# Cross attention, routing and experts in one block, with the shared outputs in halves between routing steps

**Profile.** One profiled execution on the slowest core, in us unless ns is written; L12 is line 12 of the kernel. 1 busy time (PEld: TensorE's weight loads), 2 busy tenths in 40 slices (PEclk: granted clock), 3 DMA queues, 4 the chain that ended last, 5 costly groups with the idle time before them and its releaser, 6 DMA issues. The chain is left out here.

```text
span 933.1 us, 15873 instructions
## 1 busy us (share of the span) xinstructions
PE 877.2 (94%) x5624; PEld 788.5 (85%) x5624; DVE 626.1 (67%) x1312; ACT 538.2 (58%) x1268; POOL 353.1 (38%) x258
## 2 busy tenths in 40 slices
PE   6899999999999999798998789999999999999993
PEld 6899999999999999687877677888888888888883
DVE  5656565646564646565765546888887887888886
ACT  5655555555565646325564646666656565666554
POOL 2722222222222212030154315574757575757431
PEclk9999999999999999999998799999999999999997
DMA  6300000000000000230000030212112020200002
GB/s 231 111 2 23 1 22 0 22 0 22 0 22 0 11 0 13 65 129 1 1 1 6 8 103 28 89 28 83 61 51 87 29 92 24 87 23 23 24 1 90
DMA packets 16828, 37.71 MB, mean 40 GB/s; under 512 B 2576, under 2 KB 7312, under 8 KB 15632
## 3 DMA queue, kind: packets, MB, share of 16 engines
q1 hardware_dynamic: 16144, 35.03, 10.9%
q0 software_dynamic: 640, 2.10, 0.7%
HBM read 34.50 MB, written 2.62 MB: 40 GB/s over the span
## 5 line engine op out<-in xcount | busy, mean ns | idle before, releaser
L242 POOL TENSOR_TENSOR att_probs<-att_probs,att_share 128x512 f32<-128x512 f32 x64 | 66.4, 1039 | 193.6 <-DVE att_share L528 193.6
L432 ACT ACTIVATE att_probs<-att_score,att_bias 128x128 f32<-128x128 f32 x256 | 90.7, 381 | 41.4 <-DVE att_bias L519 41.2
L1648 POOL TENSOR_TENSOR all_xT_lo<-moe_inner,all_xT_lo 128x512 fp32r<-128x512 f32 x64 | 82.5, 1290 | 83.2 <-ACT all_xT_lo L1834 80.6
L1640 POOL TENSOR_TENSOR all_xT_hi<-moe_xe,all_xT_hi 128x1024 fp32r<-128x1024 f32 x31 | 74.4, 2401 | 63.4 <-ACT all_xT_hi L1788 62.6
L565 DVE SCALAR_TENSOR_TENSOR att_OT_lo<-att_mix,att_bv,att_OT_hi 128x512 fp32r<-128x512 f32 x64 | 45.8, 750 | 58.1 <-ACT att_OT_hi L470 58.1
L1834 ACT ACTIVATE all_xT_lo<-moe_inner 128x512 fp32r<-128x512 f32 x64 | 40.3, 629 | 76.1 <-DVE moe_inner L1905 76.1
L470 ACT ACTIVATE att_OT_hi<-att_mix,att_bv 128x512 fp32r<-128x512 f32 x64 | 43.6, 704 | 66.1 <-PE att_mix L50 66.1
L48 PE MATMUL att_proj<-att_xT_hi,att_Wq_hi 128*128 128x256 f32 x256 | 74.9, 293 | 0.5
L48 PE MATMUL att_acc<-att_Wo_hi,att_OT_hi 128*128 128x256 f32 x256 | 73.0, 285 | 1.6 <-DVE att_OT_lo L565 1.6
L50 PE MATMUL att_proj<-att_xT_hi,att_Wq_lo 128*128 128x256 f32 x256 | 72.2, 282 | 0.0
L49 PE MATMUL att_proj<-att_xT_lo,att_Wq_hi 128*128 128x256 f32 x256 | 72.1, 282 | 0.0
(11 more groups left out here) (287 smaller groups left out, 2856.8 us busy)
## 6 DMA issues: line engine op xcount, KB each, us to landing
all_stage<-in_expert_w SPq DMA_DIRECT2D x8, 1152.0 KB, 5.1
moe_spread<-soft_dram SPq DMA_DIRECT2D x64, 128.0 KB
all_scale<-in_expert_scale SPq DMA_DIRECT2D x8, 320.0 KB, 5.5
att_xT<-in_xT SPq DMA_DIRECT2D x8, 256.0 KB, 3.1
att_stage<-in_Wq SPq DMA_DIRECT2D x4, 512.0 KB, 5.1
att_stage<-in_Wo SPq DMA_DIRECT2D x4, 512.0 KB, 4.6
att_x_tok<-in_x_tok POOLq DMA_DIRECT2D x8, 256.0 KB, 3.1
out<-all_r SPq DMA_DIRECT2D x4, 512.0 KB, 3.0
```

The source lines that it names most:

```text
L242: pool.tensor_tensor(p3, p3, each, ALU.mult).then_inc(prob_ready, 1)
L432: ins = act.activation(p_[:, c], score[b][:, c], ACT.Exp, bias=bias[b][:, h:h + 1], scale=SCALE, accum_out=m_[:, h:h + 1])
L1640: pool.tensor_tensor(xe[u % 2].lo[:, :], xe32[:, :], xe[u % 2].hi[:, :].bitcast(F32), ALU.subtract).then_inc(xe_lo, 1)
L1648: pool.tensor_tensor(innerT[u % 2].lo[at], inner[at], innerT[u % 2].hi[at].bitcast(F32), ALU.subtract).then_inc(inner_lo, 1)
```

**Timings so far.**

| | before |
|---|---|
| median of 3 runs | 936.45 us (934.12 to 937.34) |
| profiled execution | 934.76 us, its span 933.1 us |
| PE busy | 877.2 us (94%) |
| PEld busy | 788.5 us (85%) |
| DVE busy | 626.1 us (67%) |
| ACT busy | 538.2 us (58%) |
| POOL busy | 353.1 us (38%) |

**Reference program.**

```python
x = _layernorm(x + attn(x))            # 16 query heads, 4 key heads of 128
x = _layernorm(x + xattn(x, ctx))      # scores summed over the batch, group norm, gate, output product
x = _layernorm(x + ffn(x))

# ffn, T = 2048 tokens
scores = softmax(x @ gate_weight.T)                    # 64 routed slots
topk_w, topk_idx = top_k(scores, 6)
flat = zeros(T, 64).add(topk)[:, inv_mapping]          # (T, 8 experts, 8 ranks)
scalar = flat.sum(-1)                                  # weight of an expert
soft = softmax(where(flat == 0, -1e9, flat))           # shares within an expert
def expert(..., w):                                    # 8 of them
    xe = x + w @ muW.T
    return fused_linear(silu(fused_linear(xe, gate)) * fused_linear(xe, up), down)
y = einsum("fth,tf->th", experts, scalar)
sh = silu(x @ sh_gate.T) * (x @ sh_up.T) @ sh_down.T   # the shared expert
return y + sh
```

**Modification.** The functions `cross_and_route` and `experts` become one function with one block, `cross_route_experts`; the experts' helpers are handed to it by `experts(...)`. Buffers of the cross stage and of routing are used again for the experts: `W1` is `Wroute`, the spread shares lie in `innerT`, all eight banks are shared.

On TensorE `shared_out` is cut in two halves, the second half of a chunk comes behind `soft_out` of that chunk, the two taking turns on `y_bank[1]` for all four chunks, and the first unit of the experts with the inputs of the next two stands among the last shared products. The filler products at the start of the experts (`keep_busy`) and the barrier between the two blocks are gone.

```diff
+            def shared_out(c, i):
+                if i == 0:
+                    pe.wait_ge(inner_lo, SI * (c + 1))
+                    pe.wait_ge(turned2_lo, 2 * CHUNKS)
+                else:
+                    pe.wait_ge(softT_lo, GROUPS * (c + 1))
+                if c:
+                    pe.wait_ge(share_added, 2 * (c - 1) + i + 1)
...
             def soft_out(c):
                 pe.wait_ge(soft2_ready, c + 1)
-                if c == CHUNKS - 1:
-                    pe.wait_ge(inner_ready, SI * CHUNKS - 1)
-                elif c == CHUNKS - 2:
-                    pe.wait_ge(softT_lo, GROUPS * c)
+                if c == 0:
+                    pe.wait_ge(turned2_lo, 2 * CHUNKS)
                 else:
-                    pe.wait_ge(share_added, 2 * (c + 1))
+                    pe.wait_ge(share_added, 2 * c)
...
             logits(0)
             shared_in(0, 1)
+            logits(1)
+            shared_in(0, 2)
+            turn_kept(0)
+            shared_in(1, 0)
+            flat(0)
             turn_x2(CHUNKS - 1)
-            shared_in(0, 2)
-            logits(1)
-            shared_in(1, 0)
-            turn_kept(0)
             shared_in(1, 1)
-            flat(0)
-            shared_out(0)
             logits(2)
+            turn_kept(1)
+            shared_in(1, 2)
             soft_out(0)
-            shared_in(1, 2)
-            turn_kept(1)
+            flat(1)
             shared_in(2, 0)
-            flat(1)
-            shared_out(1)
+            shared_out(0, 0)
             logits(3)
+            turn_kept(2)
+            shared_in(2, 1)
+            shared_out(0, 1)
+            flat(2)
             soft_out(1)
-            shared_in(2, 1)
-            turn_kept(2)
             shared_in(2, 2)
-            flat(2)
             shared_in(3, 0)
+            turn_kept(3)
+            shared_out(1, 0)
+            shared_in(3, 1)
+            shared_out(1, 1)
+            pe.wait_ge(expert_ready, 1)
+            pe.wait_ge(inner_ready, SI * CHUNKS - 1)
+            inputs(0, 0, 0, 0)
+            flat(3)
+            inputs(0, 0, 1, 0)
             soft_out(2)
-            shared_in(3, 1)
-            turn_kept(3)
             shared_in(3, 2)
-            flat(3)
-            shared_out(2)
+            shared_out(2, 0)
+            low_rank(0, 0, 0)
+            inputs(0, 1, 0, 0)
+            shared_out(2, 1)
+            pe.wait_ge(inner_ready, SI * CHUNKS)
+            gate_up(0, 0, 0, True, (0,))
+            inputs(0, 1, 1, 0)
             soft_out(3)
-            shared_out(3)
+            gate_up(0, 0, 0, True, (1,))
+            inputs(0, 2, 0, 0)
+            pe.wait_ge(masked_ready2, CHUNKS)
+            gate_up(0, 0, 0, True, (2,))
+            shared_out(3, 0)
+            low_rank(0, 1, 0)
+            inputs(0, 2, 1, 0)
+            shared_out(3, 1)
+            pe.wait_ge(share_added, 2 * CHUNKS)
+            rest()
```

The programs of ScalarE and VectorE for this stretch are written out again in an order that goes with this one. GpSimd prepares the first expert's weights ahead of its remainders for the shared expert:

```diff
-            for c in range(CHUNKS - 2):
-                whole_x2(c)
-            for u in range(CHUNKS * SI):
+            first_expert(0)
+            whole_x2(0)
+            first_expert(1)
+            whole_x2(1)
+            for n in range(2, 8):
+                first_expert(n)
+            low_inner(0)
+            whole_x2(2)
+            for u in range(1, 4):
                 low_inner(u)
-                if u in (1, 2):
-                    whole_x2(CHUNKS - 3 + u)
-                if 2 <= u < 10:
-                    first_expert(u - 2)
+            whole_x2(3)
+            for u in range(4, CHUNKS * SI):
+                low_inner(u)
```

```diff
-                    if j == 1:
+                    if j == 1 and not weights:
                         for what in step_units(j, last):
-                            if weights:
-                                pe.wait_ge(w_lo, j + 5)
                             projects(what)
...
                     if j == 2 and not last:
                         pe.wait_ge(xT_lo, g + 2)
+                    if j == 0 and weights:
+                        pe.wait_ge(w_lo, 6)
+                        for what in step_units(1, last):
+                            projects(what)
...
-            with act.Fori(0, TURNS - 1) as g:
+            turn(0, False, True)
+            with act.Fori(1, TURNS - 1) as g:
                 turn(g, False)
```

More of the change, by code:

```diff
@@ L143, in self_attention @@
         pool_chunks = [n for n, c in enumerate(chunks) if c[2] == "pool"]
-        TURNED_FIRST = (0,)
+        turned_first = lambda j, first: j == 0 or first and j == 1
         AFTER = {4: 4, 6: 5}
@@ L441, in _, with turn @@
                 exps(0, 0, b)
-            def turn(g, last):
+            def turn(g, last, first=False):
                 n = 0
+                if first:
+                    for what in step_units(0, last):
+                        n += 1
+                        unit_part(what, g, n)
                 for j in range(KV):
@@ L448, in high_p @@
                         act.activation(PT[b].hi[:, :], mix[b][:, :], ACT.Copy).then_inc(pt_hi, 1)
-                    if j in TURNED_FIRST:
+                    if turned_first(j, first):
                         for b in range(PAIR):
@@ L455, in turn @@
                             exps(g, j + 1, b)
-                        if j != 1 and j not in TURNED_FIRST:
+                        if j > 1:
                             high_p(b)
-                    for what in step_units(j, last):
-                        n += 1
-                        unit_part(what, g, n)
+                    if not (first and j == 1):
+                        for what in step_units(1 if first and j == 0 else j, last):
+                            n += 1
+                            unit_part(what, g, n)
                     if j == 1:
@@ L464, in turn @@
                             high_x(g + 1)
-                        for b in range(PAIR):
-                            high_p(b)
+                        if not first:
+                            for b in range(PAIR):
+                                high_p(b)
                     for b in range(PAIR):
@@ L545, in turn @@
                             maxima(g, j + 1, b)
-                    if j in TURNED_FIRST:
+                    if turned_first(j, first):
                         for b in range(PAIR):
                             low_p(g, j, b)
+                    if first and j == 0:
+                        for what in step_units(0, last):
+                            n += 1
+                            unit_part(what, g, n)
                     for b in range(PAIR):
@@ L559, in turn @@
                             low_x(g + 1)
-                        for b in range(PAIR):
-                            low_p(g, j, b)
+                        if not first:
+                            for b in range(PAIR):
+                                low_p(g, j, b)
                     for b in range(PAIR):
@@ L583, in turn @@
                 dve.wait_ge(kept_ready, 2 * g + 2)
-            with dve.Fori(0, TURNS - 1) as g:
+            turn(0, False, True)
+            with dve.Fori(1, TURNS - 1) as g:
                 turn(g, False)
@@ L693, in cross_and_route @@
         silu = [ctxT0[:, n * CT:(n + 1) * CT] for n in range(2)]
-        inner = [m.sb(f"inner{n}", CT) for n in range(2)]
+        inner_both = m.sb("inner", 2 * CT)
+        inner = [inner_both[:, n * CT:(n + 1) * CT] for n in range(2)]
         innerT = [[m.split(f"inner{n}_{k}", CT) for k in range(SI)] for n in range(2)]
@@ L776, in cross_and_route @@
         rest3 = rest[:, :].rearrange("p (t e) -> p t e", t=TT)
+        spread = [mixing[:, :]] + [part[:, :].bitcast(F32) for part in (innerT[0][1].hi, innerT[0][1].lo, innerT[0][2].hi)]
+        moe = experts(m, bank, a, r, stats, xT, xT32, softT, share_of, soft_dram, stage, scale, W0, Wroute, dq0, W,
+                      ctxT0, inner_both, spread, innerT[0][0].hi, (mv, std, rstd, shift), soft_stored, expert_in)
         block = m.ctx.enter_context(nc.Block())
@@ L794, in _, with store_shares @@
             load_weights(sp, a, 0, stage, scale, expert_in)
+            sp.wait_ge(expert_ready, 1)
+            load_weights(sp, a, 1, stage, scale, expert_in)
             by_parity = soft_dram.rearrange("(f two k) t -> two f k t", two=GROUPS, k=F)
-            for c in range(CHUNKS):
+            load_spread, rest = moe.sync(sp)
+            def store_shares(c):
                 for n in range(GROUPS):
@@ L799, in _, with first_spread @@
                     sp.dma_start(by_parity[n, :, :, c * CT:(c + 1) * CT], softT32[:, n * CT:(n + 1) * CT]).then_inc(soft_stored, 16)
-                if c == CHUNKS - 2:
-                    sp.wait_ge(expert_ready, 1)
-                    load_weights(sp, a, 1, stage, scale, expert_in)
+            def first_spread(c):
+                sp.wait_ge(soft_stored, 16 * GROUPS * (c + 1))
+                if c:
+                    sp.wait_ge(share_y, 2 * (CHUNKS - 1))
+                load_spread(0, c)
+            store_shares(0)
```

(206 more changed lines are left out.)

908 lines of the change are left out of this document (449 added, 459 removed).

**Predicted.** TensorE was taken to bound the kernel; 936.5 less 11 us around the experts' start and 1.5 us for the first attention turn gave 924 us, between 915 and 934 us in 8 cases of 10.

**After the run.** Faster: a run takes 2.7% less time than it did.

The change makes the kernel faster: 909.3 us median (908.88 to 911.5) against 935.3 us for the kernel before, a ratio of 0.9726 (95% interval 0.9705 to 0.9746), 26.0 us less. The profiled execution after took 908.88 us, its span is 907.2 us.

A forecast was written before the change was run, and what follows sets the result against it.

The forecast's parts named there:

- The first attention turn: Two query projections move before the wait for the next probabilities; 1.5 us of the 3.0 us TensorE lacks in 20 to 40 us.
- TensorE bounds the kernel: From 580 us on TensorE's rows are full and every block waits for it.
- that it idles only around the change: TensorE's exceptions are the stretches where the change acts; in 500 to 580 us it is busy for 69.2 of 80 us.
- At most this can be won: ... 19 us: In 500 to 580 us: 10.8 us idle, 5.3 us of fillers and 3 us counted for the clock.
- I count on 11 us: Share of the 19 us expected around routing and the experts' start, since a pressed order on one bank leaves waits.
- The 2.4 us at the change of blocks and the fillers: First product behind the change of blocks waits 2.4 us; fillers bridging the experts' serial start take 5.3 us; both are dropped.
- The clock as a gain of its own: In 500 to 540 us the two slices lack 6.0 us by the clock, partly coinciding with idle time; 3 us counted.
- The turns on the shared bank as the danger: Bank turns and GpSimd's first-expert preparation stall VectorE, TensorE idles as before, its clock falls again: 940 us; slower 0.10.

**Why the prediction was wrong, and where it was right.**

The forecast was 924 us (915 to 934), faster; measured were 909.3. The direction held, and so did the mechanism in the main; the size did not: 12.5 us expected, 26.0 measured.

*The main cause.* The part that the gain hangs on most is running the experts' first unit among the last shared products. With only that undone, in the same single block and without fillers, the kernel took 924.56 us, 15.3 us more than the kernel after; up to 1.8 us of that may be a fall of the clock ahead of the moved work. It is the price of taking this part out of the new order, and not the cost of the serial start in the kernel before, which by its trace was 9.9 us beyond the unit's own products; the parts lean on each other. The first attention turn is worth 2.7 us by the medians (912.03 us with it alone put back). The 8.0 us that are left of the 26.0 go to all the rest together: the new order of routing and of the shared outputs, GpSimd's new order, and the barrier and the fillers that are gone. This remainder was not measured as one part, and no run separates its members. What was measured is that the largest wait was a matter of order: in the kernel before, moving VectorE's second add of a shared output ahead of the next chunk's choice of experts, for two chunks, took the kernel from 934.79 to 927.97 us.

*TensorE bounds the kernel: right; that it idles only around the change: not quite.* The span fell by 25.9 us, and TensorE's own account gives all of it: 14.5 us less idle, 5.3 us of fillers gone, 6.1 us of faster products. But it idles elsewhere too, for 9.1 of 80 us between 360 and 440 us in the kernel before, and of its 55.9 us of idle time 41.4 are left.

*"At most this can be won: ... 19 us": wrong, the first of the two steps that failed.* The attention turn aside, 23.3 us were won (26.0 less 2.7), 4.3 us more than this bound. The sum took TensorE's idle time from 500 us on (10.8 us). But the stretch begins before: between 480 and 500 us TensorE was idle for another 5.0 us, and the longest single wait for the adds, 4.4 us, ends at 498.2 us. The window of the kernel before:

```profile
480.00:500.00 20.00, 15.04 (x94) 12.71 (x93) 13.71 (x45) 6.68 (x12) 11.02 (x10) 0.88 0.00 0
```

The prediction named that wait by its cause and left it out of the windows it added up. It also counted 3 us for the clock, where the shared expert's first products alone (gate and up) kept TensorE busy for 5.6 us less after (41.3 us before, 35.7 after). With both corrected the bound is 10.8 + 5.0 + 5.3 + 5.6 = 26.7 us.

*"I count on 11 us": wrong, the second step that failed, and the larger one.* It took 11 of 19 because a pressed order leaves waits. Of the 12.3 us by which 11 fell short of the 23.3, 8.0 lie between the 11 and its own bound of 19. The waits that were to eat the rest, from the turns on the shared bank, did not come. Of the corrected 26.7 us, 23.3 were won. VectorE and ScalarE, about half busy before, had room: from 500 to 520 us VectorE went from 9.9 to 15.4 us of work, and TensorE lacked only 0.4 us.

*The 2.4 us at the change of blocks and the fillers: right that they go, but they are not the point.* A run without barrier and without fillers, but with the first unit in series, took 15.3 us more than the kernel after. The unit's chain of sums and copies left TensorE idle, and the clock fell to 0.83 from 540 to 560 us.

*The clock as a gain of its own: wrong as a separate term.* With fillers in the three waits for the shares the clock stayed at 1.00 behind the first of them, and the kernel before gained only about 1.3 us (ratio 0.9986, 0.9971 to 1.0001, so 2.7 us at most). TensorE waited instead for ScalarE's copy of the chosen weights, 3.4 us instead of 0.2. In the kernel after no wait for that copy is left, which fits that the faster products count there; no run tests this by itself.

*The turns on the shared bank as the danger: did not come true.* All four chunks take turns on it after, and between 430 and 580 us TensorE waits nowhere for shares and shared outputs to change places on it: its 1.6 us on this bank come ahead of the first shares, from transposed tokens still there, and 0.8 us ahead of the experts' second unit, from the last shared output. The Trainium skill, Perfetto Trace Analysis, section Optimizing Tensor Performance, Matmuls, advises to rotate independent groups of matmuls through different banks, so that emptying one overlaps with the next. The traces bear out the purpose: where no other products stood between the last turns, TensorE waited for them 1.8 and 0.9 us; where the experts' products stood there, one bank was enough.

*Why the order costs so much.* In the kernel before the share transposes could have gone at 493.8 us, when their values were ready. They went at 498.2, because VectorE did the next chunk's choice, about 3 us of short operations, ahead of the add that sets the bank free. The Trainium skill, PSUM — Partial Sum Buffer, section Engine vs sequencer instructions, says that VectorE's queue is strict FIFO. The trace agrees: the add was done only at 497.4 us, behind the choice, though its product had ended by about 492 us.

*The first attention turn: right, under-sized.* 1.5 us were expected from 3.0 us of idle time at a clock of 0.91; 2.7 came by the medians. From 20 to 40 us TensorE now works for 19.5 us at full clock instead of 17.0 at 0.91. The clock is not the reason: with the old turn put back it was 1.00 there, with 16.9 us of work.

*What stays open.* From the start of the second unit to the end the kernel after takes 364.0 us and the kernel before 362.2, so 1.8 us are given back; TensorE's waits there are alike (4.6 and 5.3 us), but it is busy for 349.9 us instead of 347.1, and no run was made on it.

**What to carry to other kernels.**

Before a bound is put on a gain, the sum should begin at the first wait that the change can reach, not at a round number: here 5.0 us lay just ahead of the window. A serial start of a stage can be hidden under the last products of the stage before, which then also fill each other's waits; fillers only keep the clock up, and here that brought little, as another engine set the pace. Where an engine waits for a buffer, look at what stands in the releasing engine's program ahead of the release: two moved lines were worth 6.8 us in the kernel before, where the whole rewrite brought 26.0.

**What the runs showed of the hardware that was not expected.**

A slow clock cost little here: the shared products at half clock (0.63 us instead of 0.39) were mostly hidden behind ScalarE, and keeping the clock up brought about 1.3 us, 2.7 at most. Taking away one fall of the clock brought another: behind a new wait of 1.5 us it fell to 0.77 from 510 to 515 us. The same wait does not always end alike: in two kernels whose programs agree up to there, TensorE waited 1.6 us for the same release, and in the 5 us behind it the clock was 1.00 in one and 0.66 in the other. A float32 product of 128 columns shows as two instructions in the trace, 72 for 36, at 0.115 us each, so a count of instructions in a group is not a count of products.
